# Finished rows scattered from the second expert loop, and a fused mask-and-maximum in attention

**Profile.** How to read it: one execution, slowest core, us unless ns; L and a number is a source line. 1 busy time by engine, 2 the same in 40 slices (tenths; PEclk the granted TensorE clock), 3 DMA queues, 4 the chain that set the end, 5 groups by cost and what they waited for, 6 DMA issues and landing times. The chain is left out here.

```text
span 1173.8 us, 21895 instructions
## 1 busy us (share of the span) xinstructions
PE 956.7 (82%) x6399; PEld 588.4 (50%) x6400; DVE 844.7 (72%) x1925; ACT 569.0 (48%) x993; POOL 405.3 (35%) x558
## 2 busy tenths in 40 slices
PE   4518999918886699999999999999998542999970
PEld 2317998817764234444443444444434321898960
DVE  6795777738898488867886778867850876777754
ACT  3513444415543456665665666655676210444430
POOL 2744555433333122211221222211222382455530
PEclk9658999959999799999998999999999765999995
DMA  8712222233874965522454555422000671222218
GB/s 296 226 52 91 75 74 76 63 116 130 299 234 183 168 84 71 86 46 37 74 73 73 74 73 73 74 43 32 20 20 1 196 234 26 87 72 76 72 54 286
DMA packets 91201, 121.56 MB, mean 104 GB/s; under 512 B 11088, under 2 KB 61296, under 8 KB 90864
## 3 DMA queue, kind: packets, MB, share of 16 engines
q1 hardware_dynamic: 78640, 95.85, 34.7%
q0 software_dynamic: 7488, 20.46, 5.6%
q10 hardware_dynamic: 4992, 4.22, 1.1%
HBM read 76.32 MB, written 43.78 MB: 102 GB/s over the span
## 5 line engine op out<-in xcount | busy, mean ns | idle before, releaser
L855 DVE TENSOR_REDUCE top_scores<-side 128x1 f32<-128x512 f32 (+3 forms) x570 | 350.2, 655 | 99.0 <-PE side L845 73.3
L1436 ACT ACTIVATE p_v<-s_ps 128x1024 f32<-128x1024 f32 (+3 forms) x384 | 301.1, 815 | 170.9 <-PE s_ps L1577 169.2
L839 PE MATMUL side<-k,q 96*128 96x512 bf16 (+2 forms) x720 | 209.5, 332 | 8.7 <-DMA k<-k_parts 7.4
L1577 PE MATMUL s_ps<-q,k 99*128 99x512 bf16 (+3 forms) x768 | 190.0, 330 | 6.9 <-DMA q<-top_rows 3.5
L1559 PE MATMUL sum_ps<-p_v,v 128*32 128x512 f32 (+3 forms) x1536 | 165.6, 503 | 2.0 <-POOL p_v L1388 1.8
L1388 POOL TENSOR_SCALAR_AFFINE_SELECT p_v<-p_v 128x256 f32<-128x256 f32 x256 | 102.5, 406 | 182.9 <-ACT p_v L1436 181.7
L839 PEld LDWEIGHTS side<-k,q 96*128 96x128 bf16 x720 | 63.3, 97 | 161.8 <-issue 98.9
L644 ACT CAST h_high<-h_cols 128x256 fp32r<-128x256 f32 x156 | 63.5, 407 | 128.1 <-DVE h_cols L696 120.1
L612 POOL DMA_INDIRECT y_tok<-y_rows,slot_out x78 | 77.0, 987 | 123.8 <-PE x_cols_ps L744 102.3
L696 DVE TENSOR_SCALAR h_cols<-h_cols_ps,b_t 128x128 f32<-128x128 f32 x312 | 87.9, 344 | 34.2 <-PE h_cols_ps L761 34.2
L1577 PEld LDWEIGHTS s_ps<-q,k 99*128 99x128 bf16 x768 | 66.5, 99 | 62.4 <-ACT p_v L1436 17.3
(11 more groups left out here) (188 smaller groups left out, 1677.5 us busy)
## 6 DMA issues: line engine op xcount, KB each, us to landing
raw<-in_L_ffn_W_dram SPq DMA_DIRECT2D x64, 256.0 KB, 3.6
q<-q_parts SPq DMA_DIRECT2D x96, 128.0 KB, 4.7
k<-k_parts SPq DMA_DIRECT2D x96, 128.0 KB, 7.3
xn_tok<-xn SPq DMA_DIRECT2D x16, 512.0 KB, 4.2
v_rows<-p_v SPq DMA_DIRECT2D x16, 512.0 KB, 7.9
v<-v_rows SPq DMA_DIRECT2D x16, 512.0 KB, 9.0
q_parts<-p_parts SPq DMA_DIRECT2D x8, 768.0 KB, 3.6
k_parts<-p_parts SPq DMA_DIRECT2D x8, 768.0 KB, 4.3
```

The lines of the kernel that those rows point to most:

```text
L839: last = nc.tensor.matmul(bank[:, m * keys:(m + 1) * keys], q[0:LANES, hd, i * P:(i + 1) * P], kk[0:LANES, hd, h * HALF:h * HALF + keys], ...
L855: return nc.vector.reduce_max(k.top[:, h, hd:hd + len(pieces), i], bank[:, 0:len(pieces) * keys].rearrange("q (m n) -> q m n", n=keys), AX_X)
L1436: nc.scalar.activation(probs[t % 2][:, p, :, 0:n], s_ps[p][:, :, 0:n], ACT.Exp).then_inc(probs_made[p], 1)
L1577: last = nc.tensor.matmul(s_ps[p][:, a, 0:n], kk[G % GROUPS][:, p * 2 + a, j * P:(j + 1) * P], q[G % GROUPS][:, p * 2 + a, first:first + n ...
```

**Old kernel.**

| what | value |
|---|---|
| time, median of 3 runs | 1176.7 us (1172.9 to 1177.58) |
| profiled execution | 1175.48 us |
| its span | 1173.8 us |
| mean granted clock of TensorE | 0.906 of full |
| PE busy | 956.7 us (82%) |
| DVE busy | 844.7 us (72%) |
| ACT busy | 569.0 us (48%) |
| POOL busy | 405.3 us (35%) |

**Task.**

```python
def ffn(x, Wr, br, W1, b1, W2, b2):
    tokens = x.reshape(-1, d)
    probs = softmax(tokens @ Wr + br)
    expert = argmax(probs); max_prob = probs[expert]
    h = relu(einsum('td,edh->teh', tokens, W1) + b1)
    y = einsum('teh,ehd->ted', h, W2) + b2
    return (y[expert] * max_prob).reshape(x.shape)

def attn(x, W_key, W_query, W_value, W_proj):
    k, q, v = proj(W_key), proj(W_query), proj(W_value)
    scores = where(causal, einsum('bhqd,bhkd->bhqk', q, k) * hd ** -0.5, -inf)
    return proj_out(einsum('bhqk,bhkd->bhqd', softmax(scores), v))

x = x + 0.5 * ffn(layernorm(x), ...)
x = x + attn(layernorm(x), ...)
x = x + 0.5 * ffn(layernorm(x), ...)
```

**Modification.** In the second mixture, routing also stores x beside xn in DRAM rows of 2 x 256 values, and works out the gate of each slot: the gate is split into three bf16 parts, each multiplied with the slot marks and gathered by matmuls like the slot's token number. The expert loop then gathers 2 KB rows (xn and x together) into a ring of 8 that lies in k.x, adds b2 into y_part, and a new VectorE instruction (finish) forms x + gate * y; GpSimd scatters that row into the output itself, where a bounds check drops the rows of unused slots. The combining stage is gone. The ring of y rows has 4 places instead of 2, in both mixtures. In attention, the mask matmul is left out for diagonal tiles of one head, and VectorE adds a wide mask and takes the maximum with one tensor_tensor_reduce, whose full result goes back into the bank. A memset of ones moves from GpSimd to VectorE.

```diff
@@ -186,12 +188,14 @@
         MARKS = 3
         at_block = sb("at_block", [P, BLOCKS, MARKS, SLOT_BLOCKS], BF16)
         past = sb("past", [P, SLOT_BLOCKS, E])
+        at_gate = xn[:].rearrange("p j d -> p (j d)").bitcast(BF16)[:, 0:BLOCKS * MARKS * SLOT_BLOCKS].rearrange(
+            "p (i m s) -> p i m s", m=MARKS, s=SLOT_BLOCKS)
 
         turned = [ps(f"turned{u}", [P, 2, KD, P]) for u in range(2)]
         logits_ps = ps("logits_ps", [HALVES * R_PAD, HALF])
         tokens_ps = ps("tokens_ps", [P, HB, HALVES * R_PAD])
         count_ps = ps("count_ps", [P, 2, E, BLOCKS])
-        slots_ps = ps("slots_ps", [P, MARKS, SLOT_BLOCKS])
+        slots_ps = ps("slots_ps", [P, 2 * MARKS, SLOT_BLOCKS])
         b1_ps = ps("b1_ps", [P, E * KH])
 
         small_in = sem("small_in")
...
@@ -239,11 +244,13 @@
             def store(b):
                 for h in range(HALVES):
                     sp.wait_ge(xn_made, b * SEQ_BLOCKS + (h + 1) * HB)
-                    sp.dma_start(k.xn_rows[bass.ds(b * SEQ_BLOCKS + h * HB, HB), :, :].rearrange("i p d -> p i d"),
+                    rows = k.xn_rows if first else k.both_rows[:, :, 0:D]
+                    sp.dma_start(rows[bass.ds(b * SEQ_BLOCKS + h * HB, HB), :, :].rearrange("i p d -> p i d"),
                                  xn[:, h * HB:(h + 1) * HB, :]).then_inc(xn_out, 16)
 
             if not first:
                 load_weights(0)
+                sp.dma_start(k.both_rows[:, :, D:2 * D].rearrange("i p d -> p i d"), k.x[:]).then_inc(x_stored, 16)
             store(0)
             if first:
                 load_weights(0)
...
@@ -383,6 +392,11 @@
             ordered(nc.vector.reduce_sum(total[:], weight[:], AX_X))
             ordered(nc.vector.reciprocal(k.gate[:], total[:]))
             ordered(nc.vector.tensor_scalar(k.gate[:], k.gate[:], 0.5, None, ALU.mult))
+            if not first:
+                ordered(nc.vector.tensor_copy(gate_part[0][:], k.gate[:]))
+                ordered(nc.vector.tensor_tensor(gate_left[:], k.gate[:], gate_part[0][:], ALU.subtract))
+                ordered(nc.vector.tensor_copy(gate_part[1][:], gate_left[:]))
+                ordered(nc.vector.tensor_tensor(gate_part[2][:], gate_left[:], gate_part[1][:], ALU.subtract))
 
             dve.wait_ge(counted, 1)
             ordered(nc.vector.tensor_tensor_scan(
@@ -427,6 +441,12 @@
             nc.vector.tensor_tensor(at_block[:, :, 1, :], at_block[:, :, 0, :],
                                     k.block_index[:].unsqueeze(2).broadcast_to([P, BLOCKS, SLOT_BLOCKS]),
                                     ALU.mult).then_inc(at_made, 1)
+            if not first:
+                dve.wait_ge(xn_out, 16 * B * HALVES)
+                for n in range(3):
+                    nc.vector.tensor_tensor(at_gate[:, :, n, :], at_block[:, :, 0, :],
+                                            gate_part[n][:].unsqueeze(2).broadcast_to([P, BLOCKS, SLOT_BLOCKS]),
+                                            ALU.mult)
             dve.wait_ge(slot_block_made, 1)
             for b in range(B):
                 some = slice(b * SEQ_BLOCKS, (b + 1) * SEQ_BLOCKS)
@@ -451,6 +471,10 @@
             ordered(nc.vector.scalar_tensor_tensor(unused[:], slots_ps[:, 0, :], 1.0,
                                                    k.unused_row[:], ALU.subtract, ALU.mult))
             ordered(nc.vector.tensor_tensor(k.slot_out[:], unused[:], slot_f[:], ALU.add))
+            if not first:
+                ordered(nc.vector.tensor_copy(k.slot_gate[:], slots_ps[:, 3, :]))
+                for n in (4, 5):
+                    ordered(nc.vector.tensor_tensor(k.slot_gate[:], k.slot_gate[:], slots_ps[:, n, :], ALU.add))
 
         @block.gpsimd
         def _(pool):
...
@@ -528,8 +552,11 @@
             for j in range(BLOCKS):
                 if j % SEQ_BLOCKS == 0:
                     pe.wait_ge(at_made, j // SEQ_BLOCKS + 2)
-                last = nc.tensor.matmul(slots_ps[:], at_row[:, j, :], at_block[:, j, :, :],
-                                        start=(j == 0), stop=(j == BLOCKS - 1))
+                last = nc.tensor.matmul(slots_ps[:, 0:MARKS, :], at_row[:, j, :], at_block[:, j, :, :],
+                                        start=(j == 0), stop=(j == BLOCKS - 1), skip_group_check=not first)
+                if not first:
+                    last = nc.tensor.matmul(slots_ps[:, MARKS:, :], at_row[:, j, :], at_gate[:, j, :, :],
+                                            start=False, stop=(j == BLOCKS - 1), skip_group_check=True)
             last.then_inc(slots_made, 1)
...
@@ -554,7 +582,13 @@
             return nc.alloc_semaphore(f"{name}_{layer}")
 
         AHEAD = 4
-        x_rows = [sb(f"x_rows{u}", [P, D]) for u in range(AHEAD)]
+        last_stage = layer == 1
+        RING = 2 * AHEAD if last_stage else AHEAD
+        if last_stage:
+            x_rows = [k.x[:, 2 * u:2 * u + 2, :].rearrange("p a d -> p (a d)") for u in range(RING)]
+        else:
+            x_rows = [sb(f"x_rows{u}", [P, D]) for u in range(RING)]
+        y_part = sb("y_part", [P, D])
 
         x_high = [sb(f"x_high{u}", [P, KD, P], F32R) for u in range(2)]
...
@@ -562,7 +596,8 @@
         h_cols = [sb(f"h_cols{u}", [P, KH, P]) for u in range(2)]
         h_high = [sb(f"h_high{u}", [P, KH, P], F32R) for u in range(2)]
         h_rest = [sb(f"h_rest{u}", [P, KH, P], F32R) for u in range(2)]
-        y_rows = [sb(f"y_rows{u}", [P, D]) for u in range(2)]
+        Y_RING = 4
...
@@ -598,29 +633,35 @@
         @block.gpsimd
         def _(pool):
             def fetch(j):
-                if j >= AHEAD:
-                    pool.wait_ge(x_turned, j - (AHEAD - 1))
+                u = j % RING
+                if j >= RING:
+                    pool.wait_ge(y_copied if last_stage else x_turned, j - (RING - 1))
                     pool.sem_inc(k.passed, 1)
                 nc.gpsimd.indirect_dma_start(
-                    out=x_rows[j % AHEAD][:], out_offset=None, in_=k.xn_tok,
-                    in_offset=bass.IndirectOffsetOnAxis(ap=k.slot_token[:, j:j + 1],
-                                                        axis=0)).then_inc(x_in[j % AHEAD], 16)
+                    out=x_rows[u][:, :], out_offset=None, in_=k.both_tok if last_stage else k.xn_tok,
+                    in_offset=bass.IndirectOffsetOnAxis(ap=k.slot_token[:, j:j + 1], axis=0)).then_inc(x_in[u], 16)
 
             def send(j):
+                u = j % Y_RING
                 pool.wait_ge(y_copied, j + 1)
                 pool.sem_inc(k.passed, 1)
-                nc.gpsimd.indirect_dma_start(
-                    out=k.y_tok, out_offset=bass.IndirectOffsetOnAxis(ap=k.slot_out[:, j:j + 1], axis=0),
-                    in_=y_rows[j % 2][:], in_offset=None).then_inc(y_out[j % 2], 16)
-
-            for j in range(AHEAD):
+                where = bass.IndirectOffsetOnAxis(ap=k.slot_out[:, j:j + 1], axis=0)
+                if last_stage:
+                    nc.gpsimd.indirect_dma_start(
+                        out=k.out_tok, out_offset=where, in_=y_rows[u][:], in_offset=None,
+                        bounds_check=N_TOK - 1, oob_is_err=False).then_inc(y_out[u], 16)
+                else:
+                    nc.gpsimd.indirect_dma_start(
+                        out=k.y_tok, out_offset=where, in_=y_rows[u][:], in_offset=None).then_inc(y_out[u], 16)
+
+            for j in range(RING):
                 fetch(j)
             for j in range(SLOT_BLOCKS):
-                if j + AHEAD < SLOT_BLOCKS:
-                    fetch(j + AHEAD)
+                if j + RING < SLOT_BLOCKS:
+                    fetch(j + RING)
                 send(j)
-            pool.wait_ge(y_out[0], 16 * (PAIRS + 1))
-            pool.wait_ge(y_out[1], 16 * PAIRS)
+            for u in range(Y_RING):
+                pool.wait_ge(y_out[u], 16 * (1 + (LAST - u) // Y_RING))
 
         @block.scalar
...
@@ -675,20 +716,34 @@
                 dve.wait_ge(x_rounded, j + 1)
                 nc.vector.tensor_tensor(x_rest[u][:], x_cols_ps[:], x_high[u][:], ALU.subtract).then_inc(x_split, 1)
 
-            def add_b2(j, n, pair):
-                e, u = dve.snap(expert[n], min_val=0, max_val=E - 1), n % 2
-                if isinstance(j, int) and j < 2:
+            def add_b2(j, n, times):
+                e, u = dve.snap(expert[n % AHEAD], min_val=0, max_val=E - 1), n % 2
+                if isinstance(j, int) and j == 0:
                     dve.wait_ge(b2_in, 16)
-                else:
-                    dve.wait_ge(y_out[u], 16 * pair)
                 dve.wait_ge(y_made, j + 1)
-                nc.vector.tensor_tensor(y_rows[u][:], y_ps[u][:],
-                                        b2[:, bass.ds(e, 1), :].rearrange("p a d -> p (a d)"),
-                                        ALU.add).then_inc(y_copied, 1)
-
-            def activate(j, n, pair=0, more=True):
-
-                e, u = dve.snap(expert[n], min_val=0, max_val=E - 1), n % 2
```

(136 more changed lines are left out.)

11 lines of the change are left out of this document (3 added, 8 removed).

**Predicted.** The prediction worked from the profile of the kernel before, summing tail -25.5, second routing +12 and +7, second expert loop 0 and attention -5 to -11.5 us, so 1165 us, range 1151 to 1184.

**Effect.** Run time went down by 1.5%.

The changed kernel takes 1157.7 us (median of 4 runs, 1154.15 to 1161.12) beside 1176.43 us of the kernel before. The ratio is 0.9849, with a 95% interval of 0.9822 to 0.9876: faster by 1.5%, clear of the noise, though less than 2%. The forecast was 1165 us.

A forecast was written before the change was run, and what follows sets the result against it.

The forecast's parts named there:

- This term: Tail behind the loop: everything from the y read-back on goes, -26 us, with about 0.5 given back for the last multiply-add.
- the halving: Attention: 240 mask matmuls dropped, 12.8 us in all, about half kept as gain, -6 us, since DVE paces some tiles.
- a second term: Attention: fused instruction estimated at 0.69 us, like the 683 ns reduction, with 1 us allowed for more.
- The rival of the forecast: Attention: fused instruction 0.25 us dearer than a reduction, attention loses 24 us, kernel 1194 us; slower had chance 0.16.
- 12 us on 4.19 MB queued ahead of the first xn store: Second routing: later normalisations wait for stores queued behind x, 4.19 MB at some 336 GB/s, +12 us.
- The three more marks, the gate operations and the slot matmuls: Second routing: three marks of 1.46 us, small gate operations, gate sums and 32 slot matmuls, partly serial, +7 us.
- The forecast of 0 for 39 multiply-adds of DVE: Second expert loop: 39 multiply-adds of 128x256 go to DVE, which has room in every block, 0 us.

**Why the forecast had the direction and most of the causes, but too small a gain.**

The kernel takes 1157.7 us against 1176.4, 18.7 us less; forecast were 11.5 less, 1165 us, in a range of 1151 to 1184. The forecast gave 0.66 to faster; the gain is clear of the noise, at 1.5%.

**The main cause: the combining stage is gone.** The forecast took from the trace of before that all from the read-back at 1147.74 us to the end at 1173.8 goes, 26 us, and that the 9 us ahead of it stay. With that stage alone left out, the kernel before took 1150.9 us, 0.9776 of its time, or 26.4 us less by that ratio. In the changed kernel 9.1 us follow the last scatter, in the one before 35.3. This term was right, and so was its reason: no other stage had work in that tail, so that its length could be read off the timeline.

**Attention: the right sign, the weights of the two engines wrong.** The forecast gave 240 dropped mask matmuls half of their 12.8 us of columns, since DVE, busy 163 of 200 us, was thought to pace part of the tiles, and expected the fused instruction to cost hardly more than the plain maximum. The stage gained 7.6 us in the traces, and putting attention back cost the kernel 8.4 us (5.6 by the ratios). With the mask left out on both engines, against the matmul kept with the plain maximum, the stage fell by 530.6 - 517.1 = 13.4 us, 56 ns for each matmul with some 10 ns of scatter. That is about all of the columns' time (the forecast's estimate, 128 columns at 2.4 GHz, is 0.053 us each; PEclk reads 0.98 over the stage) and not half. The step that failed is the halving: PE was busy 95% of the stage, its idle time hardly changed (24.4 us with the matmul, 25.9 without), and a DVE busy 72% of it (380 of 530 us) does not take a share of the pace just because it is busy. The forecast was near all the same because a second term was too small as well: the fused instruction, put at 1 us, took 521.5 - 517.1 = 4.4 us of the stage once the matmul was gone. Beside the fused instruction the matmul was worth only 528.9 - 521.5 = 7.4 us, and that this is near the forecast's half is luck, since with the plain maximum that the forecast reasoned from it was all. The Trainium skill's "TensorE: Matmul & The Clock Gate", section "Back-to-back issue gap", gives about 81 ns per 128-column matmul in a stream with weight loads, and about 56 ns for an isolated gap. Each matmul left out had a weight load of its own (PEld falls from 3685 to 3445 with PE), and 81 ns would have made 19.4 us of them; the 13.4 us measured here, among matmuls of up to 512 columns, agree with the second figure and not with the first.

The rival of the forecast, a fused instruction dearer by 0.25 us and a kernel at 1194 us, looked half true in the rows: 710 ns and an accumulator read of 140, 167 ns over the 682 of the plain maximum, together 40 us. It fell, twice. Where instructions follow each other without a gap the read overlaps the next one, and DVE's busy time over the stage grew by 10 us only; and with the fused instruction and the matmul together, the kernel took 1164.0 us, no more than with the matmul and the plain maximum (1166.1). Where the matmul is gone, the fused instruction costs something: 1157.7 against 1154.4 us without any mask, 521.5 against 517.1 in the stage. That PE then waits more for a free bank is what the waits of 400:800 suggest. In the changed kernel, weight loads of the search wait 23.5 + 16.4 = 39.9 us for DVE, and without any mask 34.0; with the matmul kept it is 25.1 beside the plain maximum and 29.3 beside the fused instruction. No run shows that wait by itself. The rows of the changed kernel (us in total, times, longest):

```profile
PEld side L905 <- DVE top_scores L920: 23.5, 78, 0.9
PEld side L905 <- DVE top_scores L1547: 16.4, 51, 0.6
```

and of the kernel without any mask:

```profile
PEld side L905 <- DVE top_scores L920: 34.0, 101, 0.9
```

**The second routing: the store of x costs less than the delay it makes.** The forecast put 12 us on 4.19 MB queued ahead of the first xn store, worked out at 336 GB/s. The second normalisation was indeed 11.6 us late. But at the last weight part the delay was 8.1 us, and with the store issued behind all loads, the routing was shorter by 7.7 us and the kernel took 1149.3 us, 8.4 less (10 by the ratios). The difference is a collision that the delay undid: the normalisation took 6.25 us beside GpSimd's subtractions, and 2.67 once it ran after them. The step that failed is "a queue's delay goes through to the end undiminished". The three more marks, the gate operations and the slot matmuls were put at +7 and make 6.2 to 6.6: 28.0 us from the last weight part to the first gather before (961.55 to 989.57), 34.2 after (961.85 to 996.09).

**The second loop: no room lost on DVE, a wait that was overlooked.** The forecast of 0 for 39 multiply-adds of DVE holds as far as it goes: with x stored behind all loads the loop took 149.1 us, with 148.9 before. But in the changed kernel's trace it took 152.3. The 2 KB gathers, eight in flight instead of four, share the DMA with the 1 MB load of b2 (the second bias), which landed after 9.1 us instead of 4.5. The DMA issues of the kernel after, 990:1030 (KB each, median us to landing):

```profile
b<-in_L_ffn_b_dram SPq DMA_DIRECT2D x1, 1024.0 KB, 9.1
x<-both_tok,slot_token POOLq DMA_INDIRECT x12, 3.7
```

the same of the kernel before, 985:1020:

```profile
b<-in_L_ffn_b_dram SPq DMA_DIRECT2D x1, 1024.0 KB, 4.5
x_rows<-xn_tok,slot_token POOLq DMA_INDIRECT x9, 3.1
```

and, in the timeline of the kernel after, the first add of b2, and PE behind it:

```profile
1012.84 0.42 DVE L732 TENSOR_TENSOR y_part<-y_ps,b 128x256 f32<-128x256 f32 x1 [2.73 <-DMA b<-in_L_ffn_b_dram]
...
1013.74 0.86 PE L794 MATMUL y_ps<-w,h_rest 128*128 x4 [1.42 <-DVE h_rest L760]
...
1015.26 0.63 PE L794 MATMUL h_ps<-w_rest,x_high 128*128 x1
```

DVE stands for 2.73 us, PE for 1.42 + 0.30, and the matmuls behind take 0.63 us instead of 0.40: PE had been busy 0.58 of the 2 us from 1012 on, and from 1014 to 1018 the granted clock is 0.65, a mean between its levels of 1.2 and 2.4 GHz, where it was 1.00 ahead of the gap. The size of this wait changes from run to run, and the loop with it: with waits of 0.7, 1.5, 1.9, 2.5 and 2.7 us in the five traces that load b2 there, the loop took 149.1, 149.7, 150.0, 150.8 and 152.3 us. With b2 loaded at once, not behind the fourth gather, there was no wait and the loop took 150.1 us, but the first gather took 1.7 us longer to its first use and the kernel took 1157.7 us as well. So b2 and the gathers delay each other, and the wait goes with a longer loop; what a good place for the load would give is open.

In sum: the forecast was 7 us short. In the traces the routing came out 4.7 us cheaper than forecast, attention 2.6 and the tail 0.7 better, the loop 3.4 dearer, so errors of both signs partly cancelled; with the 0.2 us ahead of attention that makes 4.8 us. The other 2.4 us lie between the two profiled executions, 16.3 us apart, and the medians, 18.7 apart, and are within the scatter between executions of the changed kernel, which differ by up to 7 us (1154.15 to 1161.12).

**What to carry to other kernels.**

A last pass that reads back, combines and stores can be priced from the timeline, and here it was worth all of its length, as the work that replaced it in the loop fell on an engine with room. The price of moving it, 14 us in the routing that had to prepare for it, was over half of the 26 us, and some 8 of the 14 came from where one store stood in a queue: ask where the queues lie idle before placing a bulk store. Do not split a gain between two busy engines by their busy shares: find the one that has hardly a gap and count its work in full, then price what the other engine gets in exchange: here 13.4 us off, and 4.4 back on. A delay that makes two engines stop colliding costs less than its length, and undoing the delay gives back only what it cost.

**What the runs showed of the hardware.**

- A fused add-and-maximum on DVE (128x512, PSUM in place, mask in bf16 from SBUF) is two instructions in the trace, 710 and 140 ns, but in a run of four (384 columns) they follow each other at 0.51 us: there the accumulator read stood in the way only at the end of the run, and over attention 240 of the pairs added 10 us to DVE's busy time.
- A DVE operation with two SBUF inputs stood behind one of GpSimd that had begun before it. The first of the three new gate marks took 3.53 us, the other two 1.45: it began at 980.59, GpSimd's mark operation (979.26, 3.54 long) ended at 982.80, and 982.80 + 1.45 = 984.25 is where it ended, within 0.15. In the kernel before the same happened to the first at_row operation, 3.30 us instead of 1.21, so the collision cost 2.1 us in both and only its victim changed. The Trainium skill's "SBUF — State Buffer", section "SBUF: two separate sides", calls the port pair that these two engines share an exclusive lock: the instruction that starts first holds it to its end, and the other waits. This trace agrees, with 3.53 us for 1.45.
- The last two scatters of the changed kernel, whose blocks hold unused slots alone, moved 0.00 MB together and landed after 2.1 us; in the kernel before the last two moved 0.26 MB and landed after 2.4 us. GpSimd spent 0.98 us on each in the first case and 0.97 in the second.
